# One stage in groups of two batches for Mamba output, MLP, expert combination, next norm, logits and weight folds

**Profile.** How to read it: one execution, slowest core, us unless ns; L and a number is a source line. 1 busy time by engine, 2 the same in 40 slices (tenths; PEclk the granted TensorE clock), 3 DMA queues, 4 the chain that set the end, 5 groups by cost and what they waited for, 6 DMA issues and landing times. The chain is left out here.

```text
span 1600.3 us, 21765 instructions
## 1 busy us (share of the span) xinstructions
PE 1344.0 (84%) x7552; PEld 920.1 (57%) x7560; DVE 1258.8 (79%) x2322; ACT 824.7 (52%) x1936; POOL 634.2 (40%) x592
## 2 busy tenths in 40 slices
PE   7968787879878757899885795379999999999998
PEld 5524344434333336788875573246677777777776
DVE  6669999998899899999995745828988655577667
ACT  5366565655656654566451454563454444444453
POOL 0035544325887745455423652009800212176000
PEclk9978999978887857999996698599999999999999
DMA  6013554543433213445424110200001133123001
GB/s 211 0 30 103 138 143 125 145 115 111 129 118 110 86 58 111 132 130 147 131 78 154 48 27 7 89 20 1 1 1 53 41 93 83 52 53 44 10 14 41
DMA packets 75891, 127.31 MB, mean 80 GB/s; under 512 B 11758, under 2 KB 38606, under 8 KB 75174
## 3 DMA queue, kind: packets, MB, share of 16 engines
q1 hardware_dynamic: 56326, 75.04, 15.5%
q0 software_dynamic: 19456, 50.88, 12.0%
HBM read 85.51 MB, written 40.37 MB: 79 GB/s over the span
## 5 line engine op out<-in xcount | busy, mean ns | idle before, releaser
L643 DVE TENSOR_TENSOR_SCAN sc_st<-sc_dA,sc_st 128x1024 f32<-128x1024 f32 x128 | 296.5, 2357 | 0.0
L2014 DVE COPY at_pT<-at_p_t 128x512 f32<-128x512 f32 (+1 forms) x192 | 109.3, 598 | 132.2 <-PE at_p_t L1907 132.1
L1965 ACT ACTIVATE at_pr<-at_p_s,at_nmx 128x512 f32<-128x512 f32 (+3 forms) x256 | 131.5, 527 | 130.6 <-DVE at_nmx L1991 130.5
L1191 POOL DMA_INDIRECT g_state<-xn_scratch,moe_tab x96 | 113.4, 1181 | 184.7 <-POOLq L99 101.2
L613 DVE TENSOR_TENSOR sc_st<-sc_u,sc_p_b 128x1024 f32<-128x1024 f32 x128 | 154.9, 1210 | 38.5 <-PE sc_p_b L483 22.4
L422 ACT ACTIVATE sc_dA<-sc_dt,g_state 128x511 f32<-128x511 f32 x256 | 169.2, 710 | 19.7 <-DVE sc_st L643 16.3
L1886 PE MATMUL at_p_s<-att_xaT,at_qT 128*128 128x512 f32 (+3 forms) x512 | 171.9, 458 | 0.0
L1920 PEld LDWEIGHTS at_p_o<-at_V,at_pT 128*128 128x128 f32 x1280 | 152.4, 192 | 29.6 <-issue 28.8
L1222 POOL DMA_INDIRECT g_state<-r_scratch,moe_tab x96 | 114.3, 1190 | 117.3 <-PE e_bank L1321 80.8
L513 PEld LDWEIGHTS sc_p_y<-g_ident,sc_st 128*128 128x128 f32 x1024 | 136.3, 156 | 33.7 <-issue 23.3
L1920 PE MATMUL at_p_o<-at_V,at_pT 128*128 128x128 f32 x1280 | 153.7, 275 | 1.8 <-DVE g_state L2004 1.8
(11 more groups left out here) (295 smaller groups left out, 2751.6 us busy)
## 6 DMA issues: line engine op xcount, KB each, us to landing
y_scratch<-g_state SPq DMA_DIRECT2D x24, 768.0 KB, 5.3
g_state<-W SPq DMA_DIRECT2D x48, 256.0 KB, 5.3
r_scratch<-g_state SPq DMA_DIRECT2D x16, 512.0 KB, 2.7
y_scratch<-g_state SPq DMA_DIRECT2D x24, 192.0 KB, 3.0
xn_scratch<-g_state SPq DMA_DIRECT2D x16, 256.0 KB, 4.2
g_state<-x SPq DMA_DIRECT2D x4, 512.0 KB, 5.8
g_state<-xn_scratch SPq DMA_DIRECT2D x8, 256.0 KB, 5.8
g_state<-x SPq DMA_DIRECT2D x1, 2048.0 KB, 12.5
```

The costliest lines, as they stand in the source:

```text
L643: nc.vector.tensor_tensor_scan(st[:, m % RS, :, :].rearrange("p a b -> p (a b)"), dA[:, m % 4, :, :].rearrange("p a b -> p (a b)"), st[:, ...
L1191: nc.gpsimd.indirect_dma_start(out=self.xg[:, e % 4, h, :], out_offset=None, in_=self.xn_rows, in_offset=bass.IndirectOffsetOnAxis(ap=r.ta ...
L1965: ins = nc.scalar.activation(pr[:, n % 2, bank, c:c + K], p_s[:, bank, c:c + K], ACT.Exp, bias=nmx[:, n % 2, i:i + 1], accum_out=sums[:, n ...
L2014: v.tensor_copy(pT[:, n % 2, part, 0:cols], p_t[:, PT_BANK[part], 0:cols]).then_inc(pT_ready, 1)
```

**Starting point.**

| | us |
|---|---|
| median of 3 runs | 1603.03 |
| lowest and highest | 1597.29, 1603.8 |
| the profiled execution's own time | 1602.1 |
| its span in the profile | 1600.3 |
| busy in the span: TensorE matmul | 1344.0 |
| VectorE | 1258.8 |
| ScalarE | 824.7 |
| GpSimd | 634.2 |

**Task.**

```python
x = L0_attn_Z
xn = layernorm(x)
y = mamba(xn) @ out_proj.T                    # the scan; yT holds the result before out_proj
Z_mam = rmsnorm(y + xn, norm1_w)
s = rmsnorm(gelu(Z_mam @ w1.T + b1) @ w2.T + b2 + Z_mam, norm1_w)
o = layer_norm(wk[0] * y2[back0] + wk[1] * y2[back1] + gates @ b2_experts + xn, ln_out_w, ln_out_b)
x = x + s * silu(o)                           # end of layer 0
xn = layernorm(x)                             # layer 1: also the input of its experts
logits = xn @ wg1
xa = xn / l2norm(xn) * sqrt(128) * gamma      # input of attention
M_h = q_h.T @ k_h * scale                     # folded weights, one per head
N_h = v_h.T @ wo_h
x = x + attention(xa, M, N) * silu(experts1(xn, logits))
```

**Modification.** One new function, `middle_stage`, takes the place of `mamba_output_stage`, `Moe0Output` and `attention_input_stage`. It goes through the batches in four groups of two. In turn g each engine does the MLP of group g, the projection and the expert combination of group g + 1, the last norm and the sum into x of group g - 1, and the next norm, the transposes and the logits of group g - 2; two further turns finish the last groups. The weight folds stand in turn 1. The weighing with the output norm's weights is all on GpSimd, and the roots of a group are taken per group. Loads signal separate semaphores by use, and the masks of attention are loaded in the attention stage. Expert outputs of the first six tiles (twelve gathers) are read at the end of GpSimd's work in the scan stage, the rest in the new stage with eight slots instead of four. The transposes of three kinds and the folds share two banks of PSUM, the hidden product has two instead of three, the logits one instead of two. `xaT`, M and N live in the buffer of the scan's output, and one more block that clears semaphores stands after the scan stage.

In the cut diff, helper functions that hold the same instructions as before are left out.

```diff
@@ Moe0Experts
         for e in range(E0):
             gather_r(e + self.AHEAD)
             yield
+        for i in range(2):
+            pool.wait_ge(self.stored2[i], 16 * (E0 // 2))
+        for t in range(self.early.shape[1]):
+            for k in range(2):
+                nc.gpsimd.indirect_dma_start(
+                    out=self.early[:, t, k, :], out_offset=None, in_=self.y2_rows,
+                    in_offset=bass.IndirectOffsetOnAxis(ap=r.back[:, k, t:t + 1], axis=0),
+                ).then_inc(self.early_in, 16)
@@ mamba_output_stage, Moe0Output and attention_input_stage are removed
-def mamba_output_stage(nc, w, yT, xn_rows, s_rows, beside):
...
-class Moe0Output:
...
-def attention_input_stage(nc, w, xn_dram, x_rows, xn_rows, xaT, M, N, loads):
...
@@ middle_stage is new
+def middle_stage(nc, w, r, y2_dram, xn_dram, x_dram, xn1_dram, yT, x_rows, xn_rows, s_rows, loads, early, early_in):
+    GB, YK = 2, 8
+    EARLY = early.shape[1]
+    NG, TG = B // GB, GB * TB
+    xn_flat = xn1_dram
+    y2_rows = y2_dram.rearrange("h e c n -> (h e c) n")
+    xaT = yT[:, 0, :].rearrange("p (b l) -> p b l", l=L)
...
+        p_o = s.ps("p_o", [P, L])
+        p_g = s.ps("p_g", [P, TB * D])
+        p_t = s.ps("p_t", [P, 2, L])
+        p_h = s.ps("p_h", [P, 2, L])
+        p_m = s.ps("p_m", [P, L])
+        p_l = s.ps("p_l", [P, L])
...
+        turns = []
+        for g in range(NG + 2):
+            here = [GB * g, GB * g + 1] if g < NG else []
+            back = [GB * (g - 2), GB * (g - 2) + 1] if g >= 2 else []
+            turns += [("z", b) for b in here]
+            if g == 1:
+                turns += [("w", n) for n in range(4)]
+            turns += [("n", b) for b in back] + [("a", b) for b in back]
+        place = {turn: k for k, turn in enumerate(turns)}
         @block.sync
         def _(sp):
+            def load(name, signal):
+                sp.dma_start(*loads[name]).then_inc(signal, 16)
+            def load_xn(b):
+                sp.dma_start(xn_rows[:, tiles(b), :], xn_dram[:, tiles(b), :]).then_inc(xn_in[b], 16)
+            load("out_T", first_in)
+            load_xn(0)
+            load("norm1", first_in)
+            load("b2_experts", expert_in)
+            load_xn(1)
+            for name in ("w1_T", "b1", "w2_T", "b2"):
+                load(name, mlp_in)
+            for b in range(2, 4):
+                load_xn(b)
+            for name in ("ln_out_w", "ln_out_b"):
+                load(name, ln_in)
+            for b in range(4, B):
+                load_xn(b)
+            for g in range(NG):
+                sp.dma_start(x_rows[:, group(g), :], x_dram[:, group(g), :]).then_inc(x_in[g], 16)
+            for name in ("wg1", "gamma"):
+                load(name, route_in)
+            sp.dma_start(qkv[:, :, :], w["qkv_dram"]).then_inc(qkv_in, 16)
+            sp.dma_start(wo[:, :, :], w["wo_dram"]).then_inc(qkv_in, 16)
             for b in range(B):
+                sp.wait_ge(xn_in[b], 16)
                 sp.wait_ge(normed, b + 1)
                 if b >= 4:
                     sp.wait_ge(stored[b % 4], 16 * (b // 4))
+                sp.dma_start(xn1_dram[:, tiles(b), :], xn_rows[:, tiles(b), :]).then_inc(stored[b % 4], 16)
...
+        @block.gpsimd
+        def _(pool):
+            def gather(t):
+                n = t - EARLY
+                if n >= YK:
+                    pool.wait_ge(combined, t - YK + 1)
+                for k in range(2):
+                    nc.gpsimd.indirect_dma_start(
+                        out=yk[:, n % YK, k, :], out_offset=None, in_=y2_rows,
+                        in_offset=bass.IndirectOffsetOnAxis(ap=r.back[:, k, t:t + 1], axis=0),
+                    ).then_inc(gathered[n % YK], 16)
+            def weigh(q):
+                rows = o[:, tiles(q), :]
+                pool.wait_ge(centred, TB * (q + 1))
+                nc.gpsimd.tensor_tensor(rows, rows, w["ln_out_w"][:, :].unsqueeze(1).broadcast_to([P, TB, D]),
+                                        ALU.mult).then_inc(p_chain, 1)
+                pool.wait_ge(p_chain, q + 1)
+                nc.gpsimd.tensor_tensor(rows, rows, w["ln_out_b"][:, :].unsqueeze(1).broadcast_to([P, TB, D]),
+                                        ALU.add).then_inc(weighted, 1)
+            for t in range(EARLY, 2 * TG):
+                gather(t)
+            pool.wait_ge(ln_in, 32)
+            for g in range(NG):
+                for b in range(g * GB, (g + 1) * GB):
+                    weigh(b)
+                if g + 2 < NG:
+                    for t in range((g + 2) * TG, (g + 3) * TG):
+                        gather(t)
         @block.tensor
         def _(pe):
...
+            pe.wait_ge(first_in, 32)
+            project(0)
+            bias(0)
+            project(1)
+            pe.wait_ge(mlp_in, 64)
+            for g in range(NG + 2):
+                b0, c0, n0 = GB * g, GB * (g - 2), GB * (g + 1)
+                here, back, ahead = g < NG, g >= 2, g + 1 < NG
+                if g == 2:
+                    pe.wait_ge(route_in, 32)
+                for j in range(GB):
+                    if here:
+                        turn_z(b0 + j)
+                    if ahead:
+                        project(n0 + j)
+                    if here:
+                        up(b0 + j)
+                    if g == 0 and j == 0:
+                        bias(1)
+                if g == 1:
+                    fold(0)
+                    fold(1)
+                if ahead:
+                    bias(n0)
+                if here:
+                    down(b0)
+                if back:
+                    turn_n(c0)
+                    turn_n(c0 + 1)
+                if g == 1:
+                    fold(2)
+                    fold(3)
+                if ahead:
+                    bias(n0 + 1)
+                if here:
+                    down(b0 + 1)
+                if back:
+                    for j in range(GB):
+                        turn_a(c0 + j)
+                    for j in range(GB):
+                        route(c0 + j)
         @block.scalar
         def _(act):
...
+            act.wait_ge(eps_set, 1)
+            squares_z(0)
+            squares_z(1)
+            for g in range(NG + 2):
+                b0, c0, n0 = GB * g, GB * (g - 2), GB * (g + 1)
+                here, back, ahead = g < NG, g >= 2, g + 1 < NG
+                if back:
+                    act.wait_ge(x_var, g - 1)
+                    nc.scalar.activation(x_root[:, group(g - 2)], x_root[:, group(g - 2)], ACT.Sqrt).then_inc(x_rooted, 1)
+                if here:
+                    mean_root(z_root, group(g), z_rooted)
+                if g and here:
+                    root_o(g)
+                if 1 <= g <= NG:
+                    mean_root(s_root, group(g - 1), s_rooted)
+                if back:
+                    act.wait_ge(square_ready, g - 1)
+                    nc.scalar.activation(l2[:, group(g - 2)], l2[:, group(g - 2)], ACT.Sqrt,
                                          scale=float(D)).then_inc(norm_ready, 1)
+                if g == 0:
+                    act.wait_ge(mlp_in, 64)
+                if g == 2:
+                    act.wait_ge(route_in, 32)
+                for j in range(GB):
+                    if here:
+                        copy_zT(b0 + j)
+                    if back:
+                        normalise(c0 + j)
+                    if here:
+                        gelus(b0 + j)
+                    if g and here:
+                        centre(b0 + j)
+                if g == 1:
+                    copy_fold(0)
+                    copy_fold(1)
+                if ahead:
+                    squares_z(n0)
+                    squares_z(n0 + 1)
+                if g == 0:
+                    root_o(0)
+                    centre(0)
+                    centre(1)
+                if back:
+                    for j in range(GB):
+                        copy_xnT(c0 + j)
+                if here:
+                    squares_s(b0)
+                if g == 1:
+                    copy_fold(2)
+                    copy_fold(3)
+                if back:
+                    for j in range(GB):
+                        copy_turn(("a", c0 + j), xaT[:, c0 + j, :], scale=w["gamma"])
+                    for j in range(GB):
+                        copy_logits(c0 + j)
+                if here:
+                    squares_s(b0 + 1)
+                    act.wait_ge(weighted, GB * (g + 1))
+                    nc.scalar.activation(o[:, group(g), :], o[:, group(g), :], ACT.Silu).then_inc(g_ready, 1)
+        @block.vector
+        def _(dve):
...
+            def finish(g):
+                t = group(g)
+                dve.wait_ge(s_rooted, g + 1)
+                link(v.reciprocal(s_root[:, t], s_root[:, t]))
+                for k in range(t.start, t.stop):
+                    ins = v.scalar_tensor_tensor(out=s_rows[:, k, :], in0=s_rows[:, k, :], scalar=s_root[:, k:k + 1],
```

(252 more changed lines are left out.)

400 lines of the change are left out of this document (118 added, 282 removed).

**Forecast.** Stretches led by different engines would overlap, bounded by engine work plus round trips: four turns of 35 us (140), 12 at the head, about 28 at the end, 180 us instead of 204. Predicted kernel time 1579 us, range 1560 to 1604.

**Outcome.** The edit cost 0.98% of the run time.

The changed kernel takes 1620.4 us in the median against 1603.74. The ratio, taken from executions in the fast state, is 1.0098 with a 95% interval of 1.008 to 1.0116, and one execution of the changed kernel at 4534.01 us is not in it. By this ratio the kernel is slower by 15.7 us, 1%, where 24 us were forecast to be saved. The profiled execution took 1615.95 us with a span of 1614.1. First the page after: busy time by engine.

The account below looks back on a forecast made before the run.

Parts of the forecast that it names:

- The length of a turn: New stage: each of the four main turns takes about 35 us, 140 in all.
- the term for the waits: Group starts in the new stage: round trips between engines, on top of some 31 us of work, give about 35 us.
- The handover: From scan into new stage: twelve gathers move ahead; only one more clearing of semaphores is priced, about 3 us.
- the head: Start of the new stage, before the main turns: 12 us, with a shorter weight wait.
- the last two: End of the new stage: last norm, transposes and logits that nothing overlaps, about 28 us.
- The other side: New stage: TensorE stays at granted clock 0.67, turns of 45 us, 222 us in all, kernel 1620 us; chance of slower 0.10.
- The table loads: ScalarE in the new stage: 14 loads of function tables against 5, nine more at 1.283 us, 12 us.

**Why the prediction was wrong.**

The forecast was that three stages led by different engines would overlap in one and take 180 us in place of 204, so that the kernel would be 24 us faster at 1579 us. It became 15.7 us slower by the ratio of 1.0098 (interval 1.008 to 1.0116), at 1620.4 us. The spans of the two profiled executions are 13.8 us apart, so the changed one is some 38 us from the forecast. Of these the new stage holds 27 (207.0 us from its first load to attention's first matmul, against 180) and the handover into it 11. Both causes were shown by taking each away.

**The length of a turn, the step that failed.** The forecast put the fullest turns at about 31 us of work for an engine and added a few us for round trips between the engines: 35 us for each of the four main turns. The total work came as expected: 131 us for TensorE, 109 for VectorE and 113 for ScalarE in the stage. In a single turn it was less than forecast, at most 30.6, 27.8 and 26.5 us. But the four turns took 163 us in place of 140, 41 each, so the term for the waits was several times too small. The engines take their instructions in the order of their programs, and these tie the turns together end to end. ScalarE made the squares for z, the input of the next group's MLP, early, yet took the root for its norm only after the squares of the MLP's last output, a table load, the SiLU and a second table load. In the third turn the squares were done at 946.7 us and the root came at 962.3. Until then VectorE could not scale z and TensorE could not transpose it. TensorE stood idle ahead of these transposes for 7.6, 9.5 and 7.7 us in the second, third and fourth turn; with 5.3 us at the stage's start this is 30.2. With that root and scaling moved into the turn before, and nothing else, the idle time fell to 10.9 us, the stage from 207.0 to 194.3 us, and the kernel from a ratio of 1.0098 to 1.0001. That is 12.7 us of the 27 by which the stage missed its forecast.

**The handover, a term that was missing from the sum.** Moving twelve gathers into the end of the scan was taken as work that costs nothing there. The one price named for this place, about 3 us for one more clearing of semaphores, was an estimate with no row behind it, and the 180 us do not contain it. GpSimd's last early gather ended at 854.71 us of the span, 0.6 us after the scan's last copy, and the next stage issued its first load 10.51 us later. Before, 0.27 us passed between the last copy and the first load, in the changed kernel 11.14. With the gathers put back into the new stage the kernel took 1609.79 us (ratio 1.0032), and VectorE's wait at this place fell from 13.97 to 3.97 us. With four of them left early, the last ending at 846.75, it was 3.98 us (ratio 1.0041). So the clearing costs 0.9 us. The kernel before has such a block too, ahead of its stage for the next norm, and there only 1.59 us pass from the last instruction (1015.14) to the next load (1016.73). The other 10 us came from the early gathers that reach to the scan's end. Whether it is their number or only how late the last one ends was not separated. They are not the landing of the data: by the trace the DMA engines moved their last bytes by about 856, and gathers landed 2.6 us after issue. The Trainium skill, in "DMA: Bandwidth & Descriptors", section "Anatomy of one DMA — SWDGE (gpsimd) path", gives a DMA issued by GpSimd about 2 us of fixed cost and the size over 436 GB/s, which makes an estimate of 2.2 us for a gather of 64 KB. The 2.6 us of this trace are near it, and the 10 us come on top. What GpSimd does in them no row shows, so the mechanism stays open. Nor did the early start help: from the first load to attention it was 207.0 us with the twelve early gathers and 206.8 without.

**What is left of the miss.** With the root moved the stage is still 14 us longer than forecast: the head, from the first load to the first turn, takes 15.4 us in place of 12, the four turns 150 in place of 140, the last two 29 in place of 28. The shorter wait for weights at the head did come, 4.2 us from the first load to the first matmul in place of 7.5. Within the turns part of the wait only moved. ScalarE's copies of the transposed z still stand behind the SiLU and the two table loads, and TensorE waits for them 12.1 us in place of 4.2, in the fourth turn 6.7 us at once. How much of the 10 us would go with these, and whether two banks for the hidden product in place of three cost anything, was not tested.

**The other side was named with the wrong mechanism.** The prediction's way to a slower kernel was that TensorE would stay at the low granted clock, four turns of 45 us, 1620 us. The time came out so by coincidence. The turns took 41 us, the stage was 3.3 us longer than before (207.0 against 203.7), and most of the 15.7 us is the handover. The mean granted clock was 0.79 to 0.89 in the four turns, not 0.67, and 0.78 over the whole stretch before and after; TensorE's busy time in it grew by only 3.6 us, from 127.62 to 131.24. The clock did fall after the waits: to 0.53 in the ten us from 960, nearly all of it at the lower level of 1.2 GHz, behind TensorE's idle from 955.0 to 964.5. This made the restart slower (the 16 matmuls of a projection took 3.62 us there and 2.05 at 874.59), a cost of the wait and not its cause.

**The table loads** were counted rightly, 14 at 1.283 us against 5. They cost time where they stood on the path, two of them at the end of each main turn between TensorE's last product and its next transposes. The run with the moved root has two more of them and is faster. The Trainium skill, in "ScalarE: Activation LUTs", section "What ACT_TABLE_LOAD costs", puts a switch at 1283 ns and a drain of 1380 ns on top, some 2.66 us. The load's length agrees with this trace. The drain does not show: a load starts at 958.53, 0.01 us after ScalarE's instruction before it, and the SiLU follows at 959.83, 1.30 us later, so here the measurement decides.

**What to carry to other kernels.**

Balanced busy times do not give a turn's length; walk from the last product of one turn to the first of the next through the programs of all engines, and look for anything that stands in order behind a late wait but needs only early data. Here one root of 0.3 us stood behind a SiLU and two table loads; taken a turn earlier, it cut TensorE's idle time at the start of the third turn from 9.5 to 3.6 us. Then walk the path again, as the next instruction in that queue may hold the same engine a step later. And work moved into a stage's end was free here only when its engine, GpSimd with its gathers, was done some ten us ahead of the others: look at the time between the stage's last instruction and the next stage's first one.

**What the runs showed of the hardware.**

- After the last of twelve gathers on GpSimd, the next stage's first load came 10.51 us later, the same in two kernels, though the DMA engines had moved their last bytes some 9 us before it. With four gathers, the last ending 11.4 us ahead of that load, VectorE's wait at this place was 3.98 us, as with none (3.97).
- One more block that clears semaphores between two stages added 0.9 us (VectorE's wait 3.97 us against 3.10).
- After 9.5 us of idle time TensorE's mean granted clock was 0.53 over the next stretch of ten us, and 16 matmuls took 3.62 us in place of 2.05.
- Loads of ScalarE's tables took 1.283 us each and the next activation started 0.01 to 0.02 us behind one.
